# Fetches of 128 rows in place of 125, and idle products at another place, in a graph and expert kernel

## Chip, cores and metric

One core of a Trainium2 chip runs the whole program. The metric is the device time of one execution in microseconds (us), as the median of several runs.

## What is computed

The input is `x`, 1250 tokens of 512 floats, and 40000 edges (`src`, `dst`) between them. Four blocks follow each other, each behind a layer norm and each added to `x`:

```python
x = x + L0_gnn(layernorm(x))    # 3 layers: h = relu(h @ Ws + (mean over neighbours of h) @ Wn + b)
x = x + L0_ffn(layernorm(x))    # shared SwiGLU expert + 3 of 16 experts per token
x = x + L1_gnn(layernorm(x))    # graph convolution + linear attention over the first 256 tokens, batch norms
x = x + L1_ffn(layernorm(x))    # two-level choice of the largest activations
```

The change lies at the end of the second block and at the beginning of the third. In the second block

```python
gating = sel_aff / (sel_aff.sum(axis=-1, keepdims=True) + 1e-09)     # weights of a token's 3 experts
sel_out = jnp.take_along_axis(expert_out, sel[:, :, None], axis=1)   # their 3 results
routed_out = jnp.einsum('tk,tkd->td', gating, sel_out)
out = shared_out + routed_out
```

and the third begins with the layer norm of the sum, the projections to queries, keys and values of the first 256 tokens, and statistics over all tokens.

## The kernel before

Tokens lie on partitions in 10 tiles (NT) of 125 (TP); `x_res` holds the running sum. The five engines have programs of their own, written out by hand, that wait for each other by semaphores; the order within an engine is the order of its program.

**Experts.** Each token has three slots in a DRAM tensor `slot_outs`, rows of 512 floats. The expert stage gathers tokens by blocks of 128 rows, or units of 32 (`pool_gather`, L634 and L637), multiplies them, and stores the results to `slot_outs`. The tile `slot_i` holds, for a token and k = 0 to 2, the number of its slot; VectorE fills it during routing.

**Takes.** When the last result is stored (`stored`), GpSimd issues 30 indirect fetches, one for each tile and k (`pool_take`, L628): 125 rows of `slot_outs` into one of ten places of a ring in `z_reg`. Fetch n goes to place n mod 10 and waits for add n - 10 if there was one. VectorE (`vec_taken`, L1216) waits for fetch n, multiplies it by the gate and adds it to `x_res`. Behind the third add of a tile come its moments (L434, L436), ScalarE's square root (L440), and, inside the next tile's adds, behind the first of them, the reciprocal (L444) and the normalized tile `htok` (L449). Behind the moments of tile 3 stand four small memsets (L1620 to L1624), behind those of tile 7 the first part of the statistics over tokens (L1224).

**Turnings and projections.** TensorE turns each normalized tile (`pe_turn_normed`, four transposes at L454) and ScalarE copies it to `hT` (L460). ScalarE's program does, for t = 0 to 11: the square root of tile t, then the copy of tile t - 2, then from t = 4 on the copy of a projection (L822, L827). TensorE's program turns tiles 0 to 2 (DENSE_TILES is 3), waits for the weights of queries, keys and values (`ld_qkv`), runs seven products that nobody reads (`pe_busy`, L1912, into bank 0), waits until the three turned tiles are copied, and runs the four query and key groups (16 instructions of L426 each), with the turning of tiles 3 to 6 between them; then the value groups with tiles 7 and 8, three more such products, and the rest. A product of 32-bit floats is two instructions on TensorE, so seven are 14. Behind all this stand 32 small products (L2161), the statistics of the batch norm, and the convolution.

**Queues.** SP starts the convolution's weights and the norms' rows (L605 to L608) when all 30 adds are done. GpSimd's next work behind the takes, L720, waits for those rows.

Of the kernel before, what the change touches and what calls it, by code (L numbers as in the profile page):

```python
# [9 lines left out]
I32 = mybir.dt.int32  # L10
# [5 lines left out]
N_TOK, D = 1250, 512  # L16
TP = 125
NT = N_TOK // TP
# [23 lines left out]
N_EXP, TOP_K, D_FF = 16, 3, 512  # L42
# [5 lines left out]
UNIT = 32  # L48
# [9 lines left out]
DENSE_TILES = -(-N_DENSE // TP)  # L58
# [22 lines left out]
def build(nc, a):  # L81
    with ExitStack() as ctx:
        def sb(name, shape, dt=F32):
            return ctx.enter_context(nc.sbuf_tensor("sb_" + name, shape, dt))[:]

        def sem(name):
            return ctx.enter_context(nc.semaphore(name))

        def sb_twice(name, shape):

            with nc.sbuf_tensor("sb_" + name, shape, F32) as plain:
                first = plain[:]
            return first, sb(name + "_r", shape, F32R)


        x_res = sb("x_res", [TP, NT, D])
        A_ROW = 1260
        a_reg = sb("a_reg", [128, NT * A_ROW])
# [10 lines left out]
        z_reg, z_reg_r = sb_twice("z_reg", [128, NT * D])  # L109
# [24 lines left out]
        gate_w = sb("gate_w", [128, KD, N_EXP])  # L134
        bias16 = sb("bias16", [TP, N_EXP])
        gating = sb("gating", [TP, NT, TOP_K])
        slot_i = sb("slot_i", [TP, TOP_K, NT], I32)
        list_i = sb("list_i", [TP, NT, TOP_K], I32)
        tok_id = sb("tok_id", [TP, NT], I32)
        picked = sb("picked", [TP, NT, N_EXP], BF16)  # L140
# [64 lines left out]
        def small(n, w=N_EXP * NT):  # L205
            return rt[:, n * w:(n + 1) * w]
# [11 lines left out]
        slot_f = small(13)[:, 0:TOP_K * NT].rearrange("p (t n) -> p t n", t=NT)  # L218
        unit_i = small(14)[:, 0:TOP_K * NT].bitcast(I32).rearrange("p (t n) -> p t n", t=NT)
# [44 lines left out]
        def expert_views(slot):  # L264
            w = expert_slot(slot)
            return (w[:, 0:W_UP].rearrange("p (k n) -> p k n", k=KD),
                    w[:, W_UP:].rearrange("p (k n) -> p k n", k=KD))
        ring = z_reg[0:TP, :].rearrange("p (r n) -> p r n", n=D)


        w_q, w_k, w_v = (w_reg[:, 1, n * 2048:(n + 1) * 2048].rearrange("p (k n) -> p k n", k=KD) for n in range(3))
# [81 lines left out]
        v_own, g_own = (sem(n) for n in ("vector_own", "pool_own"))  # L353
# [21 lines left out]
        route_pool, route_pe, route_act, route_vec = (sem("route_" + n) for n in ("pool", "pe", "act", "vec"))  # L375
# [66 lines left out]
        def vec_rstd(e, n, i):  # L442
            e.wait_ge(ln_std, n * NT + i + 1)
            e.reciprocal(rstd[:, i:i + 1], rstd[:, i:i + 1]).then_inc(v_own, v.up())  # L444
            rstd_step[i] = v.n

        def vec_normed(e, n, i, out):
            e.wait_ge(v_own, rstd_step[i])
            e.tensor_scalar(out, x_res[:, i, :], mv[:, i, 0:1], rstd[:, i:i + 1],  # L449
                            ALU.subtract, ALU.mult).then_inc(ln_out, 1)  # L450

        def pe_turn(e, src, b):
            for k in range(KD):
                ins = e.transpose(psum[:, b, k * TP:(k + 1) * TP], src[:, k * 128:(k + 1) * 128], ident[0:TP, 0:TP])  # L454
            ins.then_inc(turned, 1)
# [32 lines left out]
        v, g_ = Count(), Count()  # L488
# [13 lines left out]
        def run_of(e, run):  # L502
            return e.bass.s_assert_within(
                run, 0, RUNS - 1,
                skip_runtime_bounds_check_because="the loop ends before RUNS")
# [700 lines left out]
        def vec_taken(e, i):  # L1206

            for k in range(TOP_K):
                if k == 1 and i >= 1:
                    vec_rstd(e, 2, i - 1)  # L1210
                    vec_normed(e, 2, i - 1, htok[:, i - 1, :])
                n = i * TOP_K + k
                r = n % NT
                e.wait_ge(ld_take[r], 16 * (n // NT + 1))
                e.wait_ge(take_added, n)
                e.scalar_tensor_tensor(x_res[:, i, :], ring[:, r, :], gating[:, i, k:k + 1], x_res[:, i, :],  # L1216
                                       ALU.mult, ALU.add).then_inc(take_added, 1)

        def vec_token_stats(e, c):
# [121 lines left out]
        def vector(e):  # L1341
# [3 lines left out]
            e.memset(zeros, 0.0).then_inc(edge_vec, 1)  # L1345
            e.memset(eps, NORM_EPS).then_inc(edge_vec, 1)
            e.memset(minus_exact, -EXACT).then_inc(v_own, v.up())
            e.memset(a_reg[:, 0:A_ROW * NT // 2], 0.0).then_inc(v_own, v.up())

            e.wait_ge(ld_edges, 32)  # L1350
# [34 lines left out]
            for t in range(STATIC_RUNS + 2):  # L1385
                if t < STATIC_RUNS:
                    n = t % 2
# [8 lines left out]
                if t >= 2:  # L1396
                    r = t - 2
# [21 lines left out]
            with e.Fori(0, turns) as turn:  # L1419
                first = e.value_load(turn_i[0:1, bass.ds(turn_of(e, turn), 1)], min_val=0, max_val=STATIC_RUNS)  # L1420
                with e.Fori(first, RUNS) as run:
                    done = turn * RUNS + run
                    r = run_of(e, run)
# [150 lines left out]
            for k in range(TOP_K):  # L1574
                e.tensor_tensor(prod, ones_hot[k], rank, ALU.mult).then_inc(v_own, v.up())
                e.wait_ge(v_own, v.n)
                e.tensor_reduce(slot_f[:, :, k], prod, AX.X, ALU.add).then_inc(v_own, v.up())
                e.wait_ge(v_own, v.n)
                e.tensor_copy(slot_i[:, k, :], slot_f[:, :, k]).then_inc(route_vec, 1)
            e.wait_ge(route_vec, SLOT)  # L1580
            e.tensor_single_scalar(unit_i, slot_i.rearrange("p k t -> p t k"), UNIT.bit_length() - 1,
                                   ALU.arith_shift_right).then_inc(v_own, v.up())
            e.wait_ge(v_own, v.n)
            e.tensor_scalar(unit_f, unit_i, -float(N_SLOTS - 1), None, ALU.mult).then_inc(v_own, v.up())
# [28 lines left out]
            for i in range(NT):  # L1613
                vec_taken(e, i)
                e.wait_ge(take_added, TOP_K * (i + 1))
                vec_moments(e, 2, i)
                if i == DENSE_TILES:
                    e.wait_ge(stored, 1)
                    e.wait_ge(experts_over, 1)
                    e.memset(mean_w, 1.0 / N_TOK).then_inc(prep_vec, 1)  # L1620
                    e.memset(half, 0.0).then_inc(prep_vec, 1)
                    e.wait_ge(prep_vec, MEAN_W + 1)
                    for odd in range(2):
                        e.memset(half[odd * DH:(odd + 1) * DH, odd:odd + 1], 0.5).then_inc(prep_vec, 1)  # L1624
                if i == 7:
                    vec_token_stats(e, 0)
# [264 lines left out]
        def pe_turn_normed(e, i):  # L1891
            e.wait_ge(ln_out, 2 * NT + i + 1)
            if i >= 2:
                e.wait_ge(hT_in, 4 * NT + i - 1)
            pe_turn(e, htok[:, i, :], 6 + i % 2)
# [13 lines left out]
        def pe_busy(e, b, operand, n, rows=128):  # L1909

            for _ in range(n):
                e.matmul(psum[0:rows, b, :], ident[0:rows, 0:rows], operand, start=True, stop=True)  # L1912
# [59 lines left out]
        def tensor(e):  # L1972
# [9 lines left out]
            for t in range(STATIC_RUNS):  # L1982
# [5 lines left out]
                n = t % 2  # L1988
# [43 lines left out]
            for l in range(N_GNN):  # L2032
                if l > 0:
                    for i in range(NT):
                        n = l * NT + i
# [4 lines left out]
                for t in range(NT + after):  # L2040
                    for i in of_tiles(t, after):
                        n = (l + 1) * NT + i
# [6 lines left out]
                    for i in of_tiles(t, 0):  # L2049
                        n = l * NT + i  # L2050
# [79 lines left out]

            for i in range(DENSE_TILES):
                pe_turn_normed(e, i)
            e.wait_ge(ld_qkv, 16)
            pe_busy(e, 0, w_q[:, 0, :], 7)
            e.wait_ge(hT_in, 4 * NT + DENSE_TILES)
            for n in range(4):
                w, f2 = (w_q, w_k)[n // 2], n % 2
# [91 lines left out]
            for i in range(NT):  # L2229
                for h in range(2):  # L2230
                    n = 2 * i + h
# [47 lines left out]
        block.gpsimd(gpsimd)  # L2279
        block.scalar(scalar)  # L2280
        block.vector(vector)
        block.tensor(tensor)


# [51 lines left out]
```

## Time and profile before

| | us |
|---|---|
| median of 3 runs | 1445.67 (1444.0 to 1448.41) |
| profiled execution, device time | 1451.73 |
| its span, first to last instruction | 1449.9 |
| TensorE busy (matmuls) | 1309.9 (90%) |
| VectorE busy | 579.3 (40%) |
| ScalarE busy | 467.4 (32%) |
| GpSimd busy | 206.3 (14%) |

Busy shares are means over stages with different limits; what one stage is worth is read from the chain of waits and from the timeline of that stage. Times are us from the start of the span unless ns are named. PE is TensorE, PEld its weight loads, DVE VectorE, ACT ScalarE, POOL GpSimd, SP SyncE. A line number is that of the instruction in the kernel; helpers such as `group` (L426) and `pe_turn` (L454) have one line for all their uses.

### The profile page before, as it was taken

Reading aid. Unit: us, or ns where it says so; the run is one execution under the profiler, and the core shown is the slowest. Engines: PE = TensorE matmul, PEld = TensorE weight load, DVE = VectorE, ACT = ScalarE, POOL = GpSimd, SP = SyncE. Lnnn points to the kernel's source line nnn. Section 1 sums busy time; section 2 is a strip of 40 time slices with the busy share of each in tenths; the row PEclk is TensorE's granted clock in tenths of the full one; section 3 lists DMA queues with packets and bytes.
Section 4 is the critical chain, followed back from the end, with each engine's and each line's share of the span. In section 5 each row is a group of like instructions: output and inputs, shape, how many; then the busy total and the mean of one; then the engine's idle time right before and its main releaser. Section 6 shows DMA issues by size and latency. Waiting matters only on the chain.

```text
span 1449.9 us, 18234 instructions
## 1 busy us (share of the span) xinstructions
PE 1309.9 (90%) x5780; PEld 830.2 (57%) x5781; DVE 579.3 (40%) x1558; ACT 467.4 (32%) x1004; POOL 206.3 (14%) x207
## 2 busy tenths in 40 slices
PE   4899999999999899899899998798399999989787
PEld 2454485565466454477566776566264577564455
DVE  9999732111233351111111111111284333685884
ACT  5899532122122200011111111111122333227873
POOL 1000000000000064000110001111463000022460
PEclk9999999999999999999999999999789989999899
DMA  9100000000200233421426116425351000100001
GB/s 228 49 1 1 2 1 1 1 1 1 87 22 29 95 88 92 137 97 43 151 101 213 43 38 215 158 87 205 87 148 76 4 26 1 66 0 1 0 27 46
DMA packets 45296, 96.91 MB, mean 67 GB/s; under 512 B 8495, under 2 KB 10857, under 8 KB 44065
## 3 DMA queue, kind: packets, MB, share of 16 engines
q1 hardware_dynamic: 27205, 68.70, 14.3%
q0 software_dynamic: 10560, 16.23, 4.1%
q10 hardware_dynamic: 7452, 10.97, 2.1%
q8 instruction: 44, 0.72, 0.2%
q14 instruction: 35, 0.29, 0.1%
HBM read 79.72 MB, written 16.10 MB: 66 GB/s over the span
## 4 chain that ended last, share of the span: by engine, by line
PE 74%; DVE 12%; DMA 4%; ACT 3%; issue 3%; ACTq 1%; POOL 1%; DVEq 1%; POOLq 0%
PE psum L426 38%; PE psum L1800 13%; PE psum L1855 7%; PE psum L1780 4%; PE psum L1995 3%; DMA slot_outs<-sb_blk 3%; PE psum L454 1%; PE psum L1938 1%; DVE sb_hT_conv L1394 1%; PE psum L1880 1%; DMA sb_blk<-rows,sb_blk 1%; PE psum L1912 1%; PE psum L1830 1%; ACT sb_htok L799 1%; DVE sb_htok L1289 1%
## 5 line engine op out<-in xcount | busy, mean ns | idle before, releaser
L426 PE MATMUL psum<-sb_w_reg,sb_blk 128*128 128x256 f32 x896 | 206.8, 384 | 0.7 <-issue 0.7
L426 PEld LDWEIGHTS psum<-sb_w_reg,sb_blk 128*128 128x128 f32 x896 | 170.2, 193 | 33.0 <-issue 11.6
L1800 PE MATMUL psum<-sb_z_reg_r,sb_hT_conv_r 125*125 125x512 f32 x400 | 172.0, 430 | 0.2 <-issue 0.2
L426 PE MATMUL psum<-sb_w_reg,sb_hT_conv 128*125 128x512 f32 (+1 forms) x376 | 167.2, 594 | 0.0
L1800 PE MATMUL psum<-sb_htok_r,sb_hT_conv_r 125*125 125x512 f32 x300 | 118.5, 395 | 0.0
L1190 DVE TENSOR_TENSOR sb_blk<-sb_blk,psum 128x256 f32<-128x256 f32 x56 | 23.6, 421 | 224.4 <-ACT sb_blk L773 224.4
L426 PEld LDWEIGHTS psum<-sb_w_reg,sb_hT_conv 128*125 128x125 f32 (+1 forms) x376 | 68.4, 188 | 76.5 <-issue 75.9
L1855 PE MATMUL psum<-sb_w_reg,sb_blk 128*128 128x512 f32 x224 | 108.2, 605 | 2.3
L426 PE MATMUL psum<-sb_hT_conv,sb_w_reg 128*128 128x416 f32 (+3 forms) x336 | 102.5, 461 | 3.4 <-ACT sb_hT_conv L460 3.4
L752 ACT CAST sb_hT_conv_r<-sb_a_reg 125x625 fp32r<-125x625 f32 x80 | 56.1, 715 | 116.5 <-PE psum L1800 116.5
L1800 PEld LDWEIGHTS psum<-sb_z_reg_r,sb_hT_conv_r 125*125 125x125 f32 x400 | 76.7, 192 | 25.6 <-issue 7.8
L1995 PE MATMUL psum<-sb_hT_conv,sb_sil 125*125 125x400 bf16 x316 | 73.2, 357 | 15.2 <-DVE sb_a_reg L1402 6.2
L426 PEld LDWEIGHTS psum<-sb_hT_conv,sb_w_reg 128*128 128x128 f32 x336 | 63.4, 192 | 38.6 <-issue 31.7
L1995 PEld LDWEIGHTS psum<-sb_hT_conv,sb_sil 125*125 125x125 bf16 x316 | 42.8, 140 | 68.8 <-DVE sb_a_reg L1402 36.4
L1780 PE MATMUL psum<-sb_w_reg,sb_hT_conv 128*125 128x512 f32 x160 | 80.4, 593 | 1.7 <-DMA sb_w_reg<-w_gnn 1.7
L1394 DVE TENSOR_SCALAR sb_hT_conv<-sb_sil,sb_blk 125x400 bf16<-125x400 f16 x316 | 80.4, 319 | 0.0
L862 ACT ACTIVATE sb_blk<-sb_sil,sb_blk 125x125 bf16<-125x125 f16 x237 | 77.2, 391 | 7.1 <-DVE sb_blk L1356 5.6
L773 ACT ACTIVATE sb_blk<-psum 128x256 f32<-128x256 f32 x56 | 21.5, 384 | 167.8 <-PE psum L426 159.6
L426 PE MATMUL psum<-sb_w_reg,sb_z_reg 128*125 128x512 f32 x160 | 69.4, 594 | 1.3 <-ACT sb_z_reg L1015 0.7
L663 POOL IOTA sb_blk<- 125x160 f32 x1 | 0.3, 307 | 463.7 <-DVE sb_blk L1101 463.7
L1800 PEld LDWEIGHTS psum<-sb_htok_r,sb_hT_conv_r 125*125 125x125 f32 x300 | 56.3, 188 | 17.3 <-issue 4.8
L1855 PEld LDWEIGHTS psum<-sb_w_reg,sb_blk 128*128 128x128 f32 x224 | 40.2, 189 | 37.2 <-issue 26.8
(383 smaller groups left out, 1823.6 us busy)
## 6 DMA issues: line engine op xcount, KB each, us to landing
sb_hT_conv<-w_expert SPq DMA_DIRECT2D x7, 2048.0 KB, 11.2
sb_w_reg<-w_expert SPq DMA_DIRECT2D x6, 2048.0 KB, 10.2
sb_hT_conv<-w_expert SPq DMA_DIRECT2D x7, 1024.0 KB
slot_outs<-sb_blk ACTq DMA_DIRECT2D x28, 256.0 KB
sb_w_reg<-w_expert SPq DMA_DIRECT2D x6, 1024.0 KB, 12.9
sb_w_reg<-w_gnn SPq DMA_DIRECT2D x1, 4096.0 KB, 43.3
sb_w_reg<-w_qkv SPq DMA_DIRECT2D x1, 3072.0 KB, 20.1
slot_outs<-sb_blk ACTq DMA_DIRECT2D x1, 2560.0 KB, 11.3
```

Source lines behind the costliest of these rows:

```text
L426: ins = e.matmul(out, l, r, start=(n == 0), stop=(n == len(pairs) - 1))
L454: ins = e.transpose(psum[:, b, k * TP:(k + 1) * TP], src[:, k * 128:(k + 1) * 128], ident[0:TP, 0:TP])
L752: e.copy(counts_at(l, n), adj[:, h * HALF_T:(h + 1) * HALF_T, tile(i)]).then_inc(counts_in, 1)
L773: e.activation(silg[:, h, :], psum[:, 1 + h, 0:HF], ACT.Silu).then_inc(s_sil, 1)
L799: e.activation(junk[:, 0 if t >= NT else 1, :], acts[:, i, :], ACT.Sign, bias=thr[:, i:i + 1], scale=-1.0, accum_out=cnt[:, i:i + 1]).then ...
L862: e.activation(sq_lo[t % 2][:, j, :], neg_iota, ACT.Square, bias=neg_lo[:, c:c + 1], scale=-1.0).then_inc(lo_squared, 1)
L1190: e.tensor_tensor(hid[:, h * HF:(h + 1) * HF], silg[:, h, :], psum[:, 1 + h, HF:2 * HF], ALU.mult).then_inc(s_hid, 1)
L1394: e.tensor_scalar(hot_key[n][:, j, :], key_iota, key[:, c:c + 1], None, ALU.is_equal).then_inc(hot_ready, 1)
L1780: ins = e.matmul(psum[0:TP, bank, :], hT[:, k, tile(i)], w_gnn[:, 0 if own else 1, k, :], start=(k == 0), stop=(k == KD - 1))
L1800: ins = e.matmul(psum[0:TP, b, :], counts_at(l, 2 * i + n // NT)[:, s % HALF_T, :], z[s], start=(n == 0), stop=(n == len(pairs) - 1))
L1855: ins = e.matmul(psum[:, 5, :], hidT[:, k, :], w_dn[:, k, :], start=(k == 0), stop=(k == KD - 1))
L1995: ins = e.matmul(psum[0:TP, t % 3, 0:KEYS], hot_lo[n][:, j, :], hot_key[n][:, j, :], start=(j == 0), stop=(j == RUN - 1))
```

## The change

Three things are done. `slot_i` gets 128 partitions and is set to zero once at the start (rows 125 to 127 keep that zero, which is a row of `slot_outs` that exists), and each take fetches 128 rows into a ring place of 128 partitions; the adds read the first 125. The seven idle products between the third turning and the projections are gone. Three idle products of 125 rows, from the region of the edge counts (`a_reg`), stand behind the first turning and three behind the second. These no longer wait for `ld_qkv`; the projections still do.

```diff
-        slot_i = sb("slot_i", [TP, TOP_K, NT], I32)
+        slot_i = sb("slot_i", [128, TOP_K, NT], I32)
...
-        ring = z_reg[0:TP, :].rearrange("p (r n) -> p r n", n=D)
+        ring = z_reg.rearrange("p (r n) -> p r n", n=D)
...
-                e.scalar_tensor_tensor(x_res[:, i, :], ring[:, r, :], gating[:, i, k:k + 1], x_res[:, i, :],
+                e.scalar_tensor_tensor(x_res[:, i, :], ring[0:TP, r, :], gating[:, i, k:k + 1], x_res[:, i, :],
...
             e.memset(minus_exact, -EXACT).then_inc(v_own, v.up())
+
+            e.memset(slot_i, 0).then_inc(v_own, v.up())
             e.memset(a_reg[:, 0:A_ROW * NT // 2], 0.0).then_inc(v_own, v.up())
...
-                e.tensor_copy(slot_i[:, k, :], slot_f[:, :, k]).then_inc(route_vec, 1)
+                e.tensor_copy(slot_i[0:TP, k, :], slot_f[:, :, k]).then_inc(route_vec, 1)
             e.wait_ge(route_vec, SLOT)
-            e.tensor_single_scalar(unit_i, slot_i.rearrange("p k t -> p t k"), UNIT.bit_length() - 1,
+            e.tensor_single_scalar(unit_i, slot_i[0:TP].rearrange("p k t -> p t k"), UNIT.bit_length() - 1,
...
             for i in range(DENSE_TILES):
                 pe_turn_normed(e, i)
+                if i < DENSE_TILES - 1:
+                    pe_busy(e, 0, a_reg[0:TP, 0:512], 3, TP)
             e.wait_ge(ld_qkv, 16)
-            pe_busy(e, 0, w_q[:, 0, :], 7)
             e.wait_ge(hT_in, 4 * NT + DENSE_TILES)
```

## Rows read from the trace of the kernel before

**Rows 1.** Chain of waits, 1020 to 1112: start, us, what

```profile
1032.86 1.21 POOL sb_z_reg L628
...
1055.35 8.57 PE psum L1912 x14
1063.92 3.45 PE psum L426 x16
...
1092.80 3.48 PE psum L2161 x32
...
1100.01 6.04 PE psum L426 x8
...
1107.97 3.64 PE psum L426 x8
```

**Rows 2.** Timeline of VectorE and ScalarE: start, us, engine, line [idle before, releaser]

```profile
1038.92 0.75 DVE L1216 SCALAR_TENSOR_TENSOR sb_x_res<-sb_z_reg,sb_gating,sb_x_res 125x512 f32<-125x512 f32 x1 [10.78 <-DMA sb_z_reg<-slot_outs,sb_slot_i]
...
1060.41 0.75 DVE L1216 SCALAR_TENSOR_TENSOR sb_x_res<-sb_z_reg,sb_gating,sb_x_res 125x512 f32<-125x512 f32 x1 [0.42 <-DMA sb_z_reg<-slot_outs,sb_slot_i]
...
1062.15 0.29 ACT L440 ACTIVATE sb_rstd<-sb_mv,sb_eps 125x1 f32<-125x1 f32 x1 [3.90 <-DVE sb_mv L436]
1062.35 0.56 ACT L460 COPY sb_hT_conv<-psum 128x500 f32<-128x500 f32 x1
```

**Rows 3.** Groups on GpSimd, 1030 to 1100: count, busy us, mean ns, idle before

```profile
L628 POOL DMA_INDIRECT sb_z_reg<-slot_outs,sb_slot_i x30 | 38.4, 1279 | 20.3 <-ACTq L950 11.5 <-issue 7.3 <-DVE sb_x_res L1216 1.5
```

**Rows 4.** Timeline of GpSimd: one gather of 128 rows, one of 32

```profile
622.37 0.97 POOL L637 DMA_INDIRECT sb_blk<-rows,sb_blk  x1 [0.80 <-POOL sb_blk L634]
...
703.32 0.89 POOL L637 DMA_INDIRECT sb_blk<-rows,sb_blk  x1 [0.82 <-POOL sb_blk L634]
```

**Rows 5.** Landing after issue, by tile: the 30 takes, then the 44 gathers

```profile
DMA to landing us min/median/max: 5.3/5.4/5.5
...
DMA to landing us min/median/max: 2.4/3.3/7.7
```

**Rows 6.** DMA packets and MB of GpSimd's queue: 30 takes, then one 128-row gather

```profile
q0 software_dynamic: 6720, 7.71, 35.2%
...
q0 software_dynamic: 80, 0.26, 18.2%
```

**Rows 7.** Timeline of VectorE, one tile without waits for fetches

```profile
1079.18 0.73 DVE L1216 SCALAR_TENSOR_TENSOR sb_x_res<-sb_z_reg,sb_gating,sb_x_res 125x512 f32<-125x512 f32 x1
...
1080.48 1.60 DVE L1216 SCALAR_TENSOR_TENSOR sb_x_res<-sb_z_reg,sb_gating,sb_x_res 125x512 f32<-125x512 f32 x2
...
1082.95 0.73 DVE L1216 SCALAR_TENSOR_TENSOR sb_x_res<-sb_z_reg,sb_gating,sb_x_res 125x512 f32<-125x512 f32 x1
```

**Rows 8.** Timeline of TensorE's weight loads, idle products, around the clock's rise

```profile
1058.57 0.34 PEld L1912 LDWEIGHTS psum<-sb_w_reg,sb_ident 128*128 128x128 f32 x1 [0.52 <-issue]
...
1060.76 0.19 PEld L1912 LDWEIGHTS psum<-sb_w_reg,sb_ident 128*128 128x128 f32 x1 [0.24 <-issue]
```

**Rows 9.** Stretches: us, busy (count) by engine, granted clock, DMA share, GB/s

```profile
1022.83:1026.24 3.41, 3.28 (x32) 1.43 (x32) 0.00 (x0) 0.00 (x0) 0.00 (x0) 0.50 0.07 19
...
1033.07:1060.37 27.30, 8.30 (x19) 4.42 (x20) 16.38 (x34) 2.96 (x7) 22.12 (x18) 0.50 0.58 153
1060.37:1097.92 37.55, 37.55 (x173) 26.59 (x171) 28.58 (x63) 11.67 (x24) 16.04 (x13) 1.00 0.54 171
1097.92:1104.75 6.83, 5.14 (x8) 2.15 (x7) 2.85 (x5) 2.04 (x2) 5.04 (x5) 0.50 0.06 24
```

**Rows 10.** Timeline of VectorE at the start

```profile
1.16 0.06 DVE L1347 MEMSET sb_minus_exact<- 128x1 f32 x1
2.49 5.31 DVE L1348 MEMSET sb_a_reg<- 128x6300 f32 x1 [1.28 <-issue]
```

**Rows 11.** Timeline of GpSimd: take 14, and one of the longest takes

```profile
1054.93 1.19 POOL L628 DMA_INDIRECT sb_z_reg<-slot_outs,sb_slot_i  x1 [0.30 <-issue]
...
1059.41 1.66 POOL L628 DMA_INDIRECT sb_z_reg<-slot_outs,sb_slot_i  x1 [0.30 <-issue]
```

## The prediction, made before the result was known

> **What bounds the kernel now.** Read the chain of waits first, in the stretch around the edited lines. An edit in one stage is worth what it takes from the chain there. In the rows of the stretch [rows 1] read the order: the last expert's result is stored, GpSimd issues fetch after fetch, a fetch lands, VectorE adds it, normalizes, and TensorE turns the tile. Then come the 14 instructions of the seven idle products (each product is two instructions), 8.57 us, and from 1063.92 TensorE works without a gap until the small products of L2161 at 1092.80. So whatever brings the first projection (the L426 row at 1063.92) forward brings the whole stage forward, as long as TensorE stays supplied.
>
> Second, the timeline of VectorE and ScalarE shows that the idle products were not alone in holding that row [rows 2]. The projection also waits for the copy of the third turned tile (L460), which ends at 1062.35 + 0.56 = 1062.91. ScalarE runs its steps in a fixed order, and ahead of this copy stands the square root of tile 4 (L440, 1062.15). That one needs tile 4's moments, and they need its third add, number 14, at 1060.41. From that add to the end of the copy it is 2.50 us. The products therefore held the projection only 1.0 us beyond the copy; the rest is set by fetch 14. VectorE, in turn, stood idle 10.78 us for the first fetch, and had nothing else to do.
>
> **A fetch of 128 rows instead of 125.** The trace holds a near relative: the gathers of the expert stage (L637), issued by the same engine with the same kind of instruction, of 128 rows in a whole block and 32 in a part, from a DRAM tensor with rows of 2 KB. A take of 125 rows occupies GpSimd for 1279 ns in the mean, the undisturbed ones 1.19 us, with 0.30 us between two (7.3 us in 24 gaps) [rows 3]. A gather of 128 rows occupies it for 0.97 us, one of 32 rows 0.89 us [rows 4]. Landing is 5.4 us for takes against 3.3 us in the median of gathers [rows 5]. The packet lists differ as well: 6720 packets for 30 takes, or 224 each, against 80 for a gather of 128 rows (0.26 MB, the same bytes) [rows 6]. So I price a take of 128 rows as the gather of 128. It saves 0.22 us of issue and 2.1 us of landing, and I keep what the takes lose to VectorE's company, 1279 - 1190 = 0.09 us: a pace of 0.97 + 0.09 + 0.30 = 1.36 us.
> The Trainium skill (DMA: Bandwidth & Descriptors, "Anatomy of one DMA") prices such a transfer at 2.0 us plus bytes over 436 GB/s. By that 125 and 128 rows would both take about 2.6 us, an estimate from its figures, and the change would not shorten a landing: that result is rival 2. Rows 5, with 5.4 against 3.3, speak against it.
>
> Now the adds. The first take is issued at 1032.86 [rows 1], and its add begins at 1038.92, 6.06 us later [rows 2]. With 128 rows I take 3.4 us, the gather's 3.3 and a little for the queue: 1036.3. Add 14 has two bounds. By GpSimd: 1032.86 + 14 x 1.36 + 3.4 = 1055.3. By VectorE: a tile without waits takes 1082.95 - 1079.18 = 3.77 us, from its first add to its last 2.1, from its last add to the next tile's first 1.6 [rows 7]. Tile 0's last add comes two paces after its first, at 1039.0, so tile 1 begins at 1040.6, tile 4 three tiles and 0.5 us of small memsets later at 1052.4, and add 14 stands at 1054.5. The later one holds, 1055.3 (now 1060.41, so 5.1 us less). The copy then ends at 1057.8, and the projection can begin at 1057.9.
>
> **The moved products.** Seven products (14 instructions) leave the place ahead of the projection; six (12 instructions, 125 rows of a region that holds old counts) come behind the first and second turning. Two instructions of this kind start 0.85 us apart before the clock rises and 0.43 us apart behind it [rows 8]. By the paces above, the first turning ends near 1043.0; the six instructions behind it end by 1048.1 even at the low pace. The second turning then ends by 1049.2, its six by 1054.3, the third turning by 1055.4. The third copy can't start before 1057.2, and the first two are due behind square roots that come no sooner than 1048 and 1052, so nothing waits for the moved products and they cost nothing. If the adds were faster than I think by over 2 us, this cover would be gone, and the second set would cost up to 2 us.
> Taking the seven away is worth the 1.0 us by which they outlast the copy. But they also did something: the projection now runs at the full clock. TensorE had idled ahead of them, the granted clock was 0.50 from 1033.07 (1.2 GHz, the lower of its two levels), and it rose to 1.00 (2.4 GHz) at 1060.37, 5.2 us after the products began; from there to 1097.92 it is 1.00 [rows 9]. After the change TensorE works between about 1041.9 and 51 to 55, the upper end if the clock has not risen, and then has nothing to do until 1057.9. Whether the clock is then high no row shows for just this gap. The nearest one is behind L2161: between its end at 1096.28 and 1100.01 TensorE had one short group of products and stood, the clock was 0.50 from 1097.92 to 1104.75 [rows 9], and eight instructions that take 3.64 us later took 6.04 [rows 1]: 2.4 us lost. The other estimate is half of the 5.2 us the clock took to rise, 2.6. I take 2.5 us lost, with ends at 0 and at 3.4, half of the 6.83 us of that stretch; where the clock falls at all, the least is 1.7, half of the shortest such stretch near by, 3.41 us from 1022.83 [rows 9].
> The Trainium skill (TensorE: Matmul & The Clock Gate, "Loop structure matters more than you think") warns against just this, a wait for a transfer ahead of matmuls that then run cold. By that rule the 2.5 us are paid, by a projection that stays warm they are not; the row at 1100.01 sides with the rule.
>
> **Smaller edits.** The memset of the index tile is one VectorE instruction of 30 words a partition; its neighbours take 0.06 us and stand in front of a gap of 1.3 us that ends with the big memset [rows 10]: 0 to 0.1 us, taken as 0.05. A gain below nothing is excluded, since it adds work. The three surplus rows carry index 0 and land in partitions that no add reads. The slices of the index tile on VectorE change no size.
>
> **What is late next.** Behind the first projection ScalarE copies its result, and tile 5's square root stands behind that copy in its order. So from tile 6 VectorE is paced by TensorE's groups (3.45 us and a turning each), close to its own 3.77. The turned tiles are then ready 3 us or more ahead of their turn, and TensorE stays gapless. The same order holds up to L2161, and behind it the chain is that of before. SP's load of the convolution weights waits for the last add, which also comes earlier. So the whole stage shifts.
>
> **Sum.** Projection from 1063.92 to 1057.9: -6.0 (of it 5.1 by the fetches, 0.9 by the products). Clock +2.5, memset +0.05: -3.45 us. The profiled execution took 1451.73 us around its span of 1449.9, which is 6.1 above the median of the runs; it would come to 1448.3, and the median 1445.67 to 1442.2.
>
> **Rivals.** (1) The projection stays at the full clock: -6.0, so 1439.7. For it: about 9 us of nearly unbroken work before the gap. Against it: TensorE has nothing to do for 2.5 us at least, for 7 if the clock has risen early, and the 3.7 us behind L2161, partly filled, already cost 2.4 us.
> (2) A fetch of 128 lands and issues no faster than one of 125. Then the copy stays at 1062.91, the projection begins at 1062.96 instead of 1063.92, and the clock still costs 2.5: +1.5, so 1447.2. For it: the gathers read another tensor and run one at a time, the takes follow each other closely. Against it: even the first take, with no other ahead of it, needed 6.06 us. Halfway, landing shorter and pace as now: take 14 is issued at 1054.93 [rows 11], add 14 at 1058.3, -3.0 + 2.5 = -0.5.
> (3) Slower: VectorE's denser adds hold up GpSimd's issues. Some takes already occupy it 1.66 us instead of 1.19 [rows 11]. If all did, the pace would be 1.96, add 14 at 1063.7, the projection at 1066.3: +2.4, and +2.5 for the clock, so 1450.6. It turns from gain to loss at a pace of 1.6 us. For it: with shorter landings VectorE waits less, so more adds meet an issue. Against it: the mean is now only 0.09 above the undisturbed value.
> The Trainium skill (SBUF — State Buffer, "SBUF: two separate sides") says that a VectorE operation in a mode that takes both ports keeps GpSimd from writing descriptors; that is this rival's mechanism, and the row of 1.66 us [rows 11] agrees with it in kind.
>
> **How the numbers follow.** Forecast 0.60; its own range is 1440.6 to 1444.5: add 14 by VectorE alone (-6.8) with 1.7 for the clock, and a pace longer by 0.1 us (-4.6) with 3.4. Rival 1: 0.15. Rival 2 with its half-way form: 0.15. Rival 3: 0.06. Something unseen: 0.04. The range takes in rival 1 and the half-way form: 1439.2 to 1446.0. About 0.3% (4.3 us, 1441.3 and 1450.0) is what a measurement of this kernel can tell from no change. A third of the forecast (0.19), rival 1 and half of the unseen lie below it: 0.35. Rival 3 and a little lie above: 0.07. The rest, 0.58, is within.
>
> **What would show it.** Takes at about 1.0 us on GpSimd and landing near 3.3; 80 packets each; first add near 1036.3; the third L460 copy near 1057.8, if the stage starts at the same time; the projection directly behind it, its first group longer than 3.45 us, near 6; the idle products behind turnings 1 and 2 with no turning late for the copy. The prediction is wrong if takes keep 224 packets, if the first group takes 3.45 us, or if TensorE shows waits between the projection and L2161.

## The result, and the profile after

The changed kernel takes 1442.74 us in the median (1436.57 to 1447.5), against 1446.75 us (1442.22 to 1454.06) for the kernel before, timed beside it: a ratio of 0.9966, with a 95% interval of 0.9952 to 0.998. By the ratio that is 4.9 us less, between 2.9 and 6.9 (the two medians lie 4.0 apart); the forecast was 3.45 less.

The profiled execution took 1439.98 us, its span 1438.2: 11.7 less than the span of before. Most of that is not shown to come from the change. Counted from the issue of the first take (L628) to the end of the 32 small products that close the stage (L2161 before, L2164 after), the stage takes 59.9 us instead of 63.4, 3.5 less. The first take is issued 4.7 us earlier, ahead of the fetches and the moved products, and 3.5 us were saved behind the stage. Both come and go between executions: in the profiles of the experiments below the first take stands anywhere from 1025.95 to 1033.08, and the stretch from the end of the stage to the end of the span lasts either about 350 or about 354 us (392 in e6_one_input, whose later blocks work on other values). The same code as the change, profiled once more (e10_same_again), has 1029.43 and 354. From here on a time "in the stage" is counted from the issue of the first take.

The chain of waits of the changed kernel over the same stretch as [rows 1]: start, length, what.

```profile
1028.18 0.97 POOL sb_z_reg L628
...
1030.71 3.77 DMA sb_z_reg<-slot_outs,sb_slot_i
1034.50 0.76 DVE sb_x_res L1216
...
1050.24 0.76 DVE sb_x_res L1216
1051.03 0.71 DVE sb_stats L434
1051.97 0.30 ACT sb_rstd L440
1052.27 0.47 ACT sb_hT_conv L460
1052.87 6.33 PE psum L426 x16
1059.20 0.43 PE psum L454 x4
1059.63 3.46 PE psum L426 x16
...
1084.62 3.48 PE psum L2164 x32
```

The idle products are gone from the chain. It now goes through the adds, tile 4's square root and the third copy straight into the projection, at 24.7 in the stage instead of 31.06. The first group takes 6.33 us, the three after it 3.46 each, as before.

The group of the takes, their landings and GpSimd's packets, which answer to [rows 3], [rows 5] and [rows 6]:

```profile
L628 POOL DMA_INDIRECT sb_z_reg<-slot_outs,sb_slot_i x30 | 29.1, 972 | 19.2 <-ACTq L950 10.3 <-issue 6.7 <-DVE sb_x_res L1216 2.1
...
DMA to landing us min/median/max: 3.6/3.7/4.6
...
q0 software_dynamic: 2400, 7.87, 36.7%
```

A take occupies GpSimd for 972 ns in the mean instead of 1279, lands in 3.7 us instead of 5.4, and is 80 packets (2400 / 30) instead of 224.

The timeline of VectorE, which answers to [rows 2] and, at the start of the program, to [rows 10]:

```profile
1.18 0.08 DVE L1349 MEMSET sb_slot_i<- 128x30 int32 x1
2.52 5.31 DVE L1350 MEMSET sb_a_reg<- 128x6300 f32 x1 [1.26 <-issue]
...
1032.05 0.75 DVE L1216 SCALAR_TENSOR_TENSOR sb_x_res<-sb_z_reg,sb_gating,sb_x_res 125x512 f32<-125x512 f32 x1 [8.56 <-DMA sb_z_reg<-slot_outs,sb_slot_i]
...
1060.05 0.16 DVE L444 RECIPROCAL sb_rstd<-sb_rstd 125x1 f32<-125x1 f32 x1 [3.70 <-ACT sb_rstd L440]
```

The first add stands 3.87 us behind the first issue (6.06 before). Later VectorE waits 3.70 us for tile 5's square root, which stands behind the copy of the first projection in ScalarE's order.

Stretches with the clock, which answer to [rows 9]: start and end, length, busy time (count) of PE, PEld, DVE, ACT and POOL, granted clock, DMA share, GB/s.

```profile
1027.49:1041.15 13.66, 3.59 (x8) 2.03 (x9) 7.84 (x15) 1.87 (x3) 9.92 (x11) 0.50 0.66 182
1041.15:1047.97 6.82, 4.81 (x18) 2.31 (x16) 6.17 (x15) 1.20 (x4) 5.23 (x6) 1.00 0.73 207
1047.97:1058.21 10.24, 5.34 (x13) 4.29 (x14) 7.93 (x16) 1.08 (x3) 7.87 (x8) 0.50 0.71 201
1058.21:1088.93 30.72, 30.72 (x149) 22.22 (x148) 21.73 (x51) 9.97 (x21) 6.12 (x7) 1.00 0.48 159
```

The moved products do raise the clock to 1.00 (2.4 GHz), at 1041.15. But TensorE has nothing left to do from 1045.96, the clock is back at 0.50 (1.2 GHz) at 1047.97, and the first group starts in that stretch. From 1058.21 on the clock is at 1.00 and TensorE is busy for 30.72 of 30.72 us.

### The profile page after: what moved, and what is told of

Its sections match the earlier page's. It is cut to its first block, busy times and chain, and to the rows that moved or that the text cites. A ratio compares the mean times of both kernels' runs of the same rounds, so it can differ in the third digit from the quotient of the medians.

```text
span 1438.2 us, 18232 instructions
## 1 busy us (share of the span) xinstructions
PE 1307.0 (91%) x5778; PEld 828.6 (58%) x5779; DVE 578.7 (40%) x1559; ACT 466.7 (32%) x1004; POOL 197.5 (14%) x207
## 4 chain that ended last, share of the span: by engine, by line
PE 74%; DVE 13%; DMA 4%; ACT 3%; issue 3%; ACTq 1%; DVEq 1%; POOL 0%; POOLq 0%
PE psum L426 38%; PE psum L1802 13%; PE psum L1857 7%; PE psum L1782 4%; PE psum L1997 3%; DMA slot_outs<-sb_blk 3%; PE psum L454 1%; DVE sb_hT_conv L1396 1%; PE psum L1940 1%; DMA sb_blk<-rows,sb_blk 1%; PE psum L1832 1%; PE psum L1882 1%; ACT sb_htok L799 1%; DVE sb_stats L434 1%; PE psum L2213 1%
## 5 line engine op out<-in xcount | busy, mean ns | idle before, releaser
L1396 DVE TENSOR_SCALAR sb_hT_conv<-sb_sil,sb_blk 125x400 bf16<-125x400 f16 x316 | 84.1, 366 | 0.0
L1802 PEld LDWEIGHTS psum<-sb_htok_r,sb_hT_conv_r 125*125 125x125 f32 x300 | 56.3, 188 | 17.3 <-issue 4.8
L1857 PEld LDWEIGHTS psum<-sb_w_reg,sb_blk 128*128 128x128 f32 x224 | 40.2, 189 | 37.1 <-issue 26.8
```

The source lines that it names most:

```text
L1396: e.tensor_scalar(hot_key[n][:, j, :], key_iota, key[:, c:c + 1], None, ALU.is_equal).then_inc(hot_ready, 1)
L1802: ins = e.matmul(psum[0:TP, b, :], counts_at(l, 2 * i + n // NT)[:, s % HALF_T, :], z[s], start=(n == 0), stop=(n == len(pairs) - 1))
L1857: ins = e.matmul(psum[:, 5, :], hidT[:, k, :], w_dn[:, k, :], start=(k == 0), stop=(k == KD - 1))
```

## The experiments

The theory: the gain is the fetch's (packets, landing, issue); the moved products bring the projection forward by what they stood in its way, but give back as much by letting the clock fall. The first rival: the products are the gain and the fetches were hidden beside them. The second: VectorE's adds hold GpSimd's issues, so that shorter landings are partly lost.

All runs in one table, us in the stage. The last column is a median with the ratio to the kernel before and its interval; e7 and e8 were timed in one execution each.

| run | third copy ends | projection begins | first group | stage ends | time |
|---|---|---|---|---|---|
| before | 30.0 | 31.06 | 3.46 | 63.4 | |
| the change | 24.55 | 24.69 | 6.33 | 59.9 | 1442.74; 0.9966 [0.9952, 0.998] |
| e10_same_again | 25.69 | 25.84 | 5.69 | 60.4 | 1443.32; 0.998 [0.9956, 1.0005] |
| e1_rows_only | 26.61 | 26.93 | 3.46 | 59.3 | 1442.65; 0.9974 [0.9955, 0.9993] |
| e2_products_only | 30.27 | 30.41 | 5.67 | 65.0 | 1449.81; 1.0021 [1.0001, 1.0041] |
| e3_no_products | 26.80 | 26.94 | 5.50 | 61.3 | 1441.09; 0.9967 [0.9943, 0.999] |
| e4_also_third | 26.58 | 26.73 | 5.38 | 61.0 | 1441.54; 0.9969 [0.9949, 0.9988] |
| e5_copy_early | 20.58 | 20.72 | 6.70 | 56.3 | 1437.9; 0.9935 [0.991, 0.996] |
| e9_early_warm | 21.69 | 21.84 | 3.69 | 54.8 | 1440.3; 0.9955 [0.9933, 0.9977] |
| e7_rows112 | 24.35 | 24.49 | 6.26 | 59.6 | 1442.05 |
| e8_rows127 | 59.34 | 59.49 | 6.45 | 107.8 | 1490.51 |

From the end of the first group to the end of the stage every run has 28.9 us, but e9_early_warm (29.3) and e8_rows127 (41.9). So a run's stage is three terms: when the third copy ends (or the idle products, where they end later), how long the first group takes, and a constant. The timed differences agree with those of the stage within their intervals, which are 4 to 7 us wide; where kernels differ by 1 or 2 us only the stage tells them apart.

**e1_rows_only.** The 128-row fetches alone; the seven idle products are back at their old place.

```diff
-                if i < DENSE_TILES - 1:
-                    pe_busy(e, 0, a_reg[0:TP, 0:512], 3, TP)
             e.wait_ge(ld_qkv, 16)
+            pe_busy(e, 0, w_q[:, 0, :], 7)
```

> Fetches of 128 rows alone; the seven idle products stay between the third turning and the first projection. Count from the issue of the first take: before, the first projection begins at 31.06 us and the small products at L2161 end at 63.42; in the changed kernel 24.69 and 59.92, with a first group of 6.33 instead of 3.45. My theory (the fetches bring the copy forward by 5.5 us, the products keep the projection behind it at the full clock): third turning ends near 18.3, 14 instructions, the first six at the low clock, end near 26.9, first group 3.45, stage end near 59.2: 4.2 us less than before, and 0.7 less than the changed kernel. Rival (the move of the products is a gain of its own): stage end later than the changed kernel's 59.92 by 1 us or more, because the products again stand in the way.

Its chain of waits around the projection:

```profile
1045.27 0.56 DVE sb_htok L449
1045.87 1.10 PE psum L454 x4
1046.97 8.12 PE psum L1914 x14
1055.09 3.46 PE psum L426 x16
```

The stage is 4.1 us shorter than before, and 0.6 shorter than with the whole change (1.1 shorter than in e10). The products, begun earlier because the third turning comes earlier (17.7 instead of 21.4), end 0.3 us behind the third copy, and the first group runs at the full clock. So the fetches carry the gain, and the move of the products added nothing to it.

**e2_products_only.** The 125-row fetches of before, with the products moved as in the change.

> The move of the products alone; fetches of 125 rows. My theory: the third copy stays near 30.05 us after the first take's issue, the first projection begins at 30.1, runs cold and takes 6.3 us: stage end near 65.3, 1.9 us more than before. Rival (the products between the turnings keep the clock up for the projection): first group 3.45 us, stage end near 62.5, 0.95 less than before.

```profile
1061.57 0.29 ACT sb_rstd L440
1061.86 0.47 ACT sb_hT_conv L460
1062.47 5.67 PE psum L426 x16
```

The projection begins 0.65 us earlier than before, the first group takes 2.21 longer, the stage is 1.6 longer; the timed ratio lies above 1. The first rival falls: the move alone costs time.

**e3_no_products.** 128-row fetches and no idle products in this place at all.

```diff
-                if i < DENSE_TILES - 1:
-                    pe_busy(e, 0, a_reg[0:TP, 0:512], 3, TP)
```

> Fetches of 128 rows, and none of the idle products around the first three turnings (leaves out work that nobody reads). My theory: the six moved products buy nothing, since the clock has fallen again when the projection begins; stage end within 0.8 us of the changed kernel's 59.92. Rival (they shorten the cold part of the projection): stage end at least 1 us later, first group near 7 us.

The third copy ends at 26.80, not near the 24.55 of the change, although no instruction of the path to it was edited, so the stage ends 1.4 us later than in the change and misses the expected 0.8; the reason comes with e10. The first group takes 5.50 us, 2.04 above 3.46, no more than with the six moved products (5.69 to 6.33). These six buy nothing.

**e4_also_third.** The change, and six more idle products behind the third turning, to bridge the wait.

```diff
                 if i < DENSE_TILES - 1:
                     pe_busy(e, 0, a_reg[0:TP, 0:512], 3, TP)
+            pe_busy(e, 0, a_reg[0:TP, 0:512], 6, TP)
```

> The changed kernel and six more idle products (12 instructions, 5.2 us at the full clock) behind the third turning, in the gap of 6.9 us in which TensorE waits for the copy. My theory: the first projection begins at 24.7 us after the first take's issue, at most 1 us later where the clock rises late, and its first group takes 3.45: stage end near 57.0, 6.4 less than before and 2.9 less than the changed kernel. Rival (the cold first group is due to something else than the idle gap): first group again near 6.3, stage end near 59.9.

The timeline of TensorE, and the stretches with the clock:

```profile
1051.14 5.32 PE L1914 MATMUL psum<-sb_a_reg,sb_ident 125*125 125x512 f32 x12
1059.81 2.46 PE L426 MATMUL psum<-sb_hT_conv,sb_w_reg 128*128 128x256 f32 x7 [3.35 <-ACT sb_hT_conv L460]
```

```profile
1047.10:1060.70 13.60, 10.25 (x32) 4.90 (x31) 10.90 (x25) 2.28 (x6) 10.55 (x11) 1.00 0.70 189
1060.70:1064.10 3.40, 3.40 (x9) 2.67 (x9) 2.41 (x5) 0.00 (x0) 2.79 (x3) 0.50 0.66 186
```

The stage ends at 61.0, not near the 57.0 expected. The copy came 2 us later than in the change, so 3.35 us without work were left between the last idle product and the projection. The group began at the full clock, fell to 0.50 at 1060.70 while it ran, and took 5.38 us: 1.9 lost, against 2.9 in the change. The bridge has to reach the work that it is for.

**e5_copy_early.** The change, with the third turned tile's copy ahead of tile 4's square root in ScalarE's order.

```diff
-                for i in of_tiles(t, 2):
+                early = DENSE_TILES - 1
+                for i in [early - 1, early] if t == DENSE_TILES else [i for i in of_tiles(t, 2) if i != early]:
```

> The changed kernel with one move in ScalarE's order: the copy of the third turned tile stands ahead of the square root of tile 4, behind the copy of the second. My theory (the first projection is held by that square root, so by add 14): counted from the issue of the first take, the copy ends near 20.5 to 21.5 us instead of 24.6 to 26.8, the first projection begins right behind it, its first group takes 5 to 6.4 us, TensorE's groups then run without a gap, and the small products at L2161 end near 56 to 57, against 63.42 before and 59.92 in the changed kernel: near 1439 in the median. Rival (the later turnings are due too late, so TensorE waits for normalized tiles): the projection begins as early, but waits stand ahead of the turnings of tiles 5 to 9 and the stage end stays near 60.

```profile
1052.07 0.29 ACT sb_rstd L440
1052.37 0.95 ACT sb_hT_conv L460 x2
1053.32 0.14 issue
1053.45 6.70 PE psum L426 x16
```

The third copy now stands behind tile 3's square root and no longer behind tile 4's, which needs add 14. The projection begins 4.0 us earlier than in the change, and the stage ends 3.6 earlier, though its first group is the longest of all (6.70, behind a gap of 2.85 us). So in the changed kernel the order of ScalarE's steps held the projection, not its data. In the kernel before, this order held the copy too (it ends at 30.0), but the idle products held the projection 1.0 us longer, up to 31.06.

**e9_early_warm.** e5_copy_early with three idle products behind each of the three turnings, where the change has none behind the third.

```diff
-                if i < DENSE_TILES - 1:
-                    pe_busy(e, 0, a_reg[0:TP, 0:512], 3, TP)
+                pe_busy(e, 0, a_reg[0:TP, 0:512], 3, TP)
```

> The run with the early third copy, and three more idle products (six instructions, 2.6 us at the full clock) behind the third turning, which ends near 17.9 us after the first take's issue while the copy ends near 20.6. My theory (the first group runs cold because TensorE stands idle ahead of it): the first projection begins at 20.7 to 21.0, its first group takes 3.45 instead of 6.70, and the stage end falls from 56.31 to near 53.4, about 10 us less than before; the turning of the last tile then comes within half a microsecond of the time at which that tile is ready. Rival (the clock falls in spite of them, as in the run with six products and the late copy): first group above 5, stage end above 55.

The timeline of TensorE, the stretch with the clock, and the chain of waits:

```profile
1048.70 2.74 PE L1915 MATMUL psum<-sb_a_reg,sb_ident 125*125 125x512 f32 x6
1052.33 3.69 PE L426 MATMUL psum<-sb_hT_conv,sb_w_reg 128*128 128x256 f32 x16 [0.90 <-ACT sb_hT_conv L460]
```

```profile
1044.37:1085.33 40.96, 39.83 (x176) 26.65 (x174) 34.17 (x76) 12.27 (x27) 20.25 (x20) 1.00 0.62 193
```

```profile
1078.04 0.56 DVE sb_htok L449
1078.64 0.65 PE psum L454 x4
1079.29 2.58 PE psum L1915 x6
1081.87 3.48 PE psum L2164 x32
```

With a gap of 0.90 us the clock stays at 1.00 from 1044.37 to the end of the stage, and the first group takes 3.69 us. The stage is the shortest of all, 54.8, 5.1 less than with the change. It did not reach its forecast of 53.4: the projection begins 0.8 us or more late, since takes were held as in e10, and at the end the last tile's normalization (L449) is late, so that TensorE waits for VectorE and the rest behind the first group takes 29.3 us instead of 28.9. By the timed runs e5_copy_early and e9_early_warm are both faster than the kernel before, and neither is told apart from the other.

**e10_same_again.** The changed kernel once more, since the copy stands at 24.55 in one profile and at 26.6 to 26.8 in three kernels with the same fetches.

> The changed kernel once more. Theory (whether the early takes are held by the adds is settled by some 0.2 us in the landing of the first takes, and differs between executions of the same kernel): the third copy ends either near 24.6 us after the first issue or near 26.7, and the stage at 59.9 or near 61.2, with take 5 at 0.95 or near 1.43 us accordingly. Rival (the changed kernel never meets it): 24.6 and 59.9 again, whatever the landing.

It ends at 25.69, between the two, with the same code as the change. What differs is how long GpSimd is held in a take. The timeline of GpSimd and VectorE in the changed kernel, around take 5:

```profile
1034.45 0.95 POOL L628 DMA_INDIRECT sb_z_reg<-slot_outs,sb_slot_i  x1 [0.30 <-issue]
...
1034.50 0.75 DVE L1216 SCALAR_TENSOR_TENSOR sb_x_res<-sb_z_reg,sb_gating,sb_x_res 125x512 f32<-125x512 f32 x1 [0.36 <-DMA sb_z_reg<-slot_outs,sb_slot_i]
```

and in e10_same_again:

```profile
1035.70 1.38 POOL L628 DMA_INDIRECT sb_z_reg<-slot_outs,sb_slot_i  x1 [0.30 <-issue]
...
1034.66 1.60 DVE L1216 SCALAR_TENSOR_TENSOR sb_x_res<-sb_z_reg,sb_gating,sb_x_res 125x512 f32<-125x512 f32 x2 [0.51 <-DMA sb_z_reg<-slot_outs,sb_slot_i]
```

The last row is two adds, and the take is issued while the second of them runs. It stands still until that add has ended: 1034.66 + 1.60 = 1036.26 is 0.56 behind the begin of the take at 1035.70. All but the first 0.13 of it is lost, and 0.95 + 0.43 = 1.38. With hold = end of the add - (start of the take + 0.13) all 30 takes of e3, e4 and e9 come out within some 30 ns. An add that starts only after the issue does it no harm (1034.50 against 1034.45), nor does one that starts just ahead of it: two takes of e7_rows112 are issued 0.00 and 0.08 us behind the start of an add and take 0.92 us all the same. Every add that had run for 0.12 us or more held its take by that rule.

So small differences of the early landings decide which takes meet an add. Take 5 (counted from 0) is issued at 6.27 or 6.28 in the stage in the change and in e1, e3, e4, e5, e9 and e10. The third add of the first tile begins at 6.32 in the change and e5, where that take is not held, and at 6.08 to 6.15 in the other five, where it is. The mean issue is 972 and 977 ns in the first two and 1030 to 1061 in the others, and with the change's order of ScalarE the copy moves with it, by up to 2.3 us. This is rival 3's mechanism, at a small price.

**e6_one_input.** The adds replaced by an instruction of about the same length with one operand in SBUF instead of two. The values of later blocks change with it, so its time is left aside.

```diff
-                e.scalar_tensor_tensor(x_res[:, i, :], ring[0:TP, r, :], gating[:, i, k:k + 1], x_res[:, i, :],
-                                       ALU.mult, ALU.add).then_inc(take_added, 1)
+                e.bn_stats(stats[:, i, :], ring[0:TP, r, :]).then_inc(take_added, 1)
```

> The changed kernel with each of VectorE's 30 adds of a fetched tile replaced by statistics of the fetched rows (leaves out the sum over experts): 0.69 us instead of 0.75, and one operand read from SBUF instead of two. Theory (a take that is issued while an add of two SBUF operands runs is held until that add ends; in three profiles of the 128-row takes, 11 to 14 of the first 20 takes are 1.0 to 1.44 us instead of 0.95 where this falls together): the takes' mean falls to 0.96 or less, with delays only where the normalization at L449 runs. Rival (any VectorE work holds them, or the descriptors themselves vary): mean stays at 1.03 or above.

The takes one by one, grouped: least / median / most ns, first and last:

```profile
L628 POOL DMA_INDIRECT sb_z_reg<-slot_outs,sb_slot_i x30: 942/947/1062, 1030.7 to 1067.3; - x30
```

The long holds are gone (most 1062 ns, where a held take has up to 1450), and the takes that are issued while a statistics instruction runs are not held at all. So VectorE's activity as such does not hold a take. But the adds are not alone in it. The three longest takes here (1004 to 1062 ns) were issued while a normalization (L449) ran, and they end by the same rule; the longest, in the timeline:

```profile
1043.00 0.55 DVE L449 TENSOR_SCALAR sb_htok<-sb_x_res,sb_mv,sb_rstd 125x512 f32<-125x512 f32 x1
...
1043.30 1.06 POOL L628 DMA_INDIRECT sb_z_reg<-slot_outs,sb_slot_i  x1 [0.30 <-issue]
```

The normalization reads one tile and two columns, and writes a whole tile like the add, where the statistics write 6 numbers a row. Whether the operands or the result make an instruction hold a take was not tested apart. The Trainium skill (SBUF — State Buffer, "Who interferes with whom") says that a VectorE instruction with two SBUF inputs contends with a GpSimd instruction that reads SBUF, and that the order of issue decides who waits. For the adds the traces agree with the first, with 1.38 us against 0.95; of the second they show one side only, since an add that starts behind the issue keeps its 0.75 us.

**e7_rows112 and e8_rows127.** The change with other row counts in the take: 112, shown here, where the add takes 112 partitions too, and 127, where the add is that of the change. With 112 the experts' part is left out for 13 tokens of each tile.

```diff
-                    ring[:, r, :], None, outs_dram,
-                    bass.IndirectOffsetOnAxis(ap=slot_i[:, k, i:i + 1], axis=0)).then_inc(ld_take[r], 16)
+                    ring[0:112, r, :], None, outs_dram,
+                    bass.IndirectOffsetOnAxis(ap=slot_i[0:112, k, i:i + 1], axis=0)).then_inc(ld_take[r], 16)
```

> The changed kernel with takes of 112 rows, 16 x 7 (leaves out the experts' part for 13 tokens of each tile; the adds take 112 partitions). Theory A (a count that 16 divides is spread over all DMA engines): 0.95 us or a little less on GpSimd, packets of 4 KB as 56 and 16 small ones, first add 3.8 us after the first issue, as with 128. Theory B (only a full 128 or a multiple of 32 is cheap): 1.19 us, 200 packets or more, first add near 6.

> The changed kernel with takes of 127 rows, a prime. Theory A (the number of DMA engines is the largest count up to 16 that divides the rows; the Trainium skill, DMA: Bandwidth & Descriptors, says so): one engine carries all 260 KB, so at 159 ns for a pair of rows, from the packet times of the gathers, a take needs about 10 us more than the 1.7 us to its first packet: first add near 12 us. Theory B (what matters is that 125 is not 128, by whatever step): first add near 6, as with 125.

Issue time, landing and packets of e7_rows112:

```profile
L628 POOL DMA_INDIRECT sb_z_reg<-slot_outs,sb_slot_i x30: 919/928/1284, 1030.2 to 1066.9; - x30
...
DMA to landing us min/median/max: 3.3/3.5/5.0
...
q0 software_dynamic: 2400, 6.88, 35.4%
```

and of e8_rows127:

```profile
L628 POOL DMA_INDIRECT sb_z_reg<-slot_outs,sb_slot_i x30: 2533/2542/2867, 1026.8 to 1110.2; - x30
...
DMA to landing us min/median/max: 14.8/16.1/17.4
...
q0 software_dynamic: 31200, 8.03, 47.7%
```

112 rows behave as 128 do: 80 packets (72 were expected), 0.93 us of issue, 3.5 us to land. 127 rows make 1040 packets of a take, 2.54 us of issue and 16.1 us to land; I had put the first add near 12, and it came at 16.2. The whole kernel is then some 42 us slower (1490.51 against a median of 1448.43 for the kernel before). So it is not the number of rows that counts, and not that 125 is below 128, but how it divides. The Trainium skill (DMA: Bandwidth & Descriptors, "Why a DMA increments its semaphore by 16 and not by 1") spreads a transfer over the largest count of engines up to 16 that divides its rows. By that rule it is 16 for 112 and 128, 5 for 125, 1 for 127. The landings agree in their order, 3.5 and 3.7, 5.4, 16.1 us. The traces also agree in how much of the 16 DMA engines' time the first take's packets fill while no later take moves data. In the change (1029.90 to 1030.60), the kernel before (1035.36 to 1036.36) and e8_rows127 (1031.82 to 1032.82), as packets, MB and share of 16 engines:

```profile
q0 software_dynamic: 25, 0.10, 82.8%
...
q0 software_dynamic: 51, 0.07, 29.1%
...
q0 software_dynamic: 10, 0.02, 6.9%
```

That is the time of 13.2, 4.7 and 1.1 engines. Which engines they are no record here says.

## Why the prediction came out as it did

**The fetch was priced from the right relative.** The gather of 128 rows [rows 3 to 6] gave 0.97 us of issue and a landing of 3.3; measured are 0.95 undisturbed and 3.7. The first add was put at 3.4 behind the first issue and came at 3.87, a term mis-sized by 0.5 us. The takes follow each other closely and the gathers run one by one, which may be the reason; it is not shown. Rival 2 falls by the issue of 0.95 us, the landing of 3.7 and the 80 packets, and e7 and e8 show that it is how the row count divides that decides.

**The bound of add 14 was named wrongly, at nearly the right time.** I put add 14 at 22.4 in the stage, bound by GpSimd at a pace of 1.36 us. In the profile of the change it came at 22.06, with a mean issue of 0.972 us, a pace of 1.27, and the chain goes through VectorE's adds and moments, not through GpSimd. The term of 0.09 us for VectorE's company was mis-sized there: the change's profile has 0.02. My bound by VectorE was 21.6; with the first add 0.5 us later it gives 22.1, which is what was measured. That the wrong bound gave nearly the right time is luck: the two lay within 0.8 us of each other.

In e1, e3, e4, e9 and e10 the mean has 0.08 to 0.11 of it, as I took it, and VectorE waits again for fetches, up to 1.1 us at a time, so that GpSimd is the bound as named. But add 14 stands at 23.2 to 24.3 there, since the holds fall on the early takes: the first 14 have 0.12 to 0.13 each. Where no add held an early take (the change, e5, e6 and e7) it stands at 21.9 to 22.2. So the same code can run under either bound.

**The projection** came 6.37 us earlier by the chains (31.06 to 24.69), and 5.2 in e10; the forecast was 6.0. The moved products cost nothing on the way, as told: the third turning ends at 17.8, 6.9 us ahead of the projection.

**The clock** was to cost 2.5 us, and cost 6.33 - 3.46 = 2.87 in the change, 1.9 to 3.2 in the runs that have a gap of 2.8 us or more. Both estimates of the prediction (2.4 from the rows behind L2161, 2.6 from the rise) lie within that. What I had not drawn from it is that a move which gains 0.9 us on the path and loses 2.5 is a loss: e1 and e2 show it.

**The memset** takes 0.08 us in place of 0.05, of which 0.03 reach the big memset behind it, which starts at 2.52 instead of 2.49.

**What is late next** came as told: VectorE waits for tile 5's square root and TensorE works without a gap, so that the whole stage shifts. The sum was -3.45; the stage of the change has 63.4 - 59.9 = 3.5, e10 has 3.0. The timed runs have 4.9 with an interval that holds both, and the runs of e10, the same code, 2.9 with an interval from 6.4 less to 0.7 more.

**Rival 1** (the clock stays up) falls by the granted clock of 0.50 at the first group; e9 shows a projection that keeps the full clock, behind a gap of 0.90 us. **Rival 3** was real in kind and small in size: about 0.1 us in the mean take and 1.1 to 2.3 us at the third copy in the runs that met it, far from the pace of 1.6 at which it would have eaten the gain.

What stays open: why the first take is issued at times that differ by 7 us between the profiles, and why the rest behind the stage takes 350 or 354 us. No run here was made for either.

## What to carry to other kernels

Look at the divisors of the row count of an indirect fetch that GpSimd issues, before its size: rounding 125 up to 128 moves more bytes, with a third of the packets, and lands 1.7 us earlier. Idle products are of use only if they reach up to the work that needs the clock (it stayed at 1.00 in e9, where they end 0.90 us ahead of it, and fell in the runs where they end 2.85 us ahead or more), so ask of each set when that work will start after the change; a set that seems to stand in the way may be what makes the next group fast. And when a wait ends with a step of an ordered engine, see whether that step needs the one in front of it: moving one copy (e5) was worth 3.6 us in this stage, on top of the change's 3.5.

## What the runs showed that I had not expected

A take of 127 rows is far worse than one of 125: 1040 packets against 224, 16.1 us to land against 5.4, 2.54 us of issue against 1.19. A single add of VectorE holds the issue of a take up to its own end (0.95 to 1.45 us), if it has run for 0.12 us when the issue begins, and not if it starts 0.05 us later; a normalization does so too, statistics do not. So one and the same kernel has its projection at 24.7 or 25.8 in the stage. And the loss from a fallen clock doesn't follow the length of the gap: 2.85 us without work cost 3.2 us in the first group (e5), 3.35 us cost 1.9 (e4, where the group still started at the full clock), 8.19 us cost 2.0 (e3).
